# A four-stage kernel whose first stage issues its own input transfers, in place of a loading block

## The diff under test

The loading block is gone. Its transfers are issued, in the same order, by SyncE inside the block of the Mamba stage, and the fills of the two constants stand at the head of GpSimd's program there. The first part of `x` gets a semaphore of its own. VectorE waits for it, computes the statistics of the first sequence, then waits for all constants and does the setup; ScalarE waits for the constants too. GpSimd and TensorE wait for the setup as before.

```diff
     with nc.Block() as block:
+        @block.sync
+        def _(sp):
+            g["load"](sp)
         @block.vector
         def _(v):
+            def stats(i):
+                if i == 1:
+                    v.wait_ge(g["x_rest"], 16)
+                if i >= 1 and i <= 3:
+                    v.wait_ge(u_ready.sem, u_ready.at(i - 1))
+                for t in range(TL):
+                    v.bn_stats(BN[:, t, :], X[:, tokens(i, t), :]).then_inc(bn.sem, 1)
+                v.wait_ge(bn.sem, bn.at(i))
+                for t in range(TL):
+                    v.bn_aggr(AG[:, t, :], BN[:, t, :]).then_inc(ag_ready.sem, 1)
+
+            v.wait_ge(*g["x_first"])
+            stats(0)
+            v.wait_ge(*g["loaded"])
             v.tensor_scalar(conv_b, conv_b, 0.5, None, ALU.mult).then_inc(setup, 1)
...
             v.tensor_scalar(NEGA[:], NEGA[:], -1.0, None, ALU.mult).then_inc(setup, 1)
-            def stats(i):
...
-            pipeline(A_VECTOR_ORDER, dict(stats=stats, normalise=normalise, ...
+            pipeline(A_VECTOR_ORDER, dict(stats=lambda i: stats(i) if i else None, normalise=normalise, ...
         @block.gpsimd
         def _(p):
+            p.memset(mhalf[:], -0.5).then_inc(g["filled"], 1)
+            p.memset(g["magic"][:], -MAGIC).then_inc(g["filled"], 1)
+            p.wait_ge(g["filled"], 2)
             p.wait_ge(setup, 9)
...
         @block.scalar
         def _(a):
+            a.wait_ge(*g["loaded"])
             a.activation(NEGA[:], a_log, ACT.Exp).then_inc(a_exp, 1)
...
-        with nc.Block() as block:
-            @block.sync
-            def _(sp):
-                sp.dma_start(g["X"][:, 0:TL, :], xd[:, 0:TL, :]).then_inc(first, 16)
-                sp.dma_start(g["consts"][:], dram["consts"]).then_inc(first, 16)
-                for name in now[1:]:
-                    sp.dma_start(w[name][:], source(name)).then_inc(first, 16)
-                sp.dma_start(w["masks"][:], source("masks")).then_inc(g["masks_in"], 16)
-                sp.dma_start(g["X"][:, TL:NT, :], xd[:, TL:NT, :]).then_inc(g["x_rest"], 16)
-                for name in rest[1:]:
-                    sp.dma_start(w[name][:], source(name)).then_inc(later, 16)
-                sp.wait_ge(first, 16 * (1 + len(now)))
-            @block.gpsimd
-            def _(p):
-                p.memset(g["mhalf"][:], -0.5).then_inc(filled, 1)
-                p.memset(g["magic"][:], -MAGIC).then_inc(filled, 1)
-                p.wait_ge(filled, 2)
+        x_first = sem("x_first")
+        def load(sp):
+            sp.dma_start(g["X"][:, 0:TL, :], xd[:, 0:TL, :]).then_inc(x_first, 16)
+            sp.dma_start(g["consts"][:], dram["consts"]).then_inc(first, 16)
+            for name in now[1:]:
+                sp.dma_start(w[name][:], source(name)).then_inc(first, 16)
+            sp.dma_start(w["masks"][:], source("masks")).then_inc(g["masks_in"], 16)
+            sp.dma_start(g["X"][:, TL:NT, :], xd[:, TL:NT, :]).then_inc(g["x_rest"], 16)
+            for name in rest[1:]:
+                sp.dma_start(w[name][:], source(name)).then_inc(later, 16)
+        g["load"], g["x_first"], g["loaded"], g["filled"] = load, (x_first, 16), (first, 16 * len(now)), filled
```

More of the change, by code:

```diff
@@ L388, in add @@
                 last.then_inc(x_out[p].sem, 1)
-            pipeline(A_VECTOR_ORDER, dict(stats=stats, normalise=normalise, residual=residual, silu=silu,
+            pipeline(A_VECTOR_ORDER, dict(stats=lambda i: stats(i) if i else None, normalise=normalise, residual=residual, silu=silu,
                                           raw_step=raw_step, gate=gate, soften=soften, softened=softened,
```

## The computation

```python
x = x + _L0_attn_ref(_layernorm(x), ln_w, ln_b, in_proj_w, conv_w, conv_b, dt_bias, A_log, D, norm_w, out_proj_w)

def _L0_attn_ref(x, ...):
    mu = x.mean(-1, keepdims=True)
    var = ((x - mu) ** 2).mean(-1, keepdims=True)
    h = (x - mu) / jnp.sqrt(var + 1e-05) * ln_w + ln_b
    zxbcdt = h @ in_proj_w.T
    ...
    xBC = jax.nn.silu(conv)          # conv with conv_w, conv_b over xBC
    A = -jnp.exp(A_log)
    Y = _ssd(xs * dt[..., None], dt * A, Bm, Cm) + D[None, None, :, None] * xs
    y = y * jax.nn.silu(z)
    y = y * jax.lax.rsqrt(jnp.mean(y * y, -1, keepdims=True) + 1e-05) * norm_w
    return y @ out_proj_w.T + x
```

## Where the time went without the edit

| | |
|---|---|
| median of 3 runs | 1630.23 us (1625.28 to 1633.12) |
| profiled execution | 1626.39 us, its span 1624.6 us |
| granted TensorE clock, mean | 0.922 |
| PE busy | 1334.3 us (82%) |
| VectorE (DVE) busy | 1144.5 us (70%) |
| GpSimd (POOL) busy | 1099.4 us (68%) |
| ScalarE (ACT) busy | 906.0 us (56%) |
| DMA bytes in the first 40 us | 4.50 MB |

### Its profile

How to read it: one execution, slowest core, us unless ns; L and a number is a source line. 1 busy time by engine, 2 the same in 40 slices (tenths; PEclk the granted TensorE clock), 3 DMA queues, 4 the chain that set the end, 5 groups by cost and what they waited for, 6 DMA issues and landing times. The chain is left out here.

```text
span 1624.6 us, 37396 instructions
## 1 busy us (share of the span) xinstructions
PE 1334.3 (82%) x15421; PEld 920.8 (57%) x15421; DVE 1144.5 (70%) x2702; ACT 906.0 (56%) x1583; POOL 1099.4 (68%) x1116
## 2 busy tenths in 40 slices
PE   2688778456554699999995589999999999999986
PEld 1466566335443356666552366776667666676664
DVE  2888988578973678888751567777777777777753
ACT  2666656234443066777663456666666666666652
POOL 3888887168785356666533777777777777777750
PEclk9889989767787699999997899999999999999998
DMA  3000000000000111111102000000000000000000
GB/s 111 1 1 1 1 1 1 0 0 1 1 1 20 43 41 43 46 46 44 43 3 86 1 5 5 6 5 5 6 5 5 5 4 5 12 12 11 12 12 23
DMA packets 34652, 27.46 MB, mean 17 GB/s; under 512 B 14961, under 2 KB 32562, under 8 KB 34482
## 3 DMA queue, kind: packets, MB, share of 16 engines
q1 hardware_dynamic: 34482, 25.07, 4.9%
HBM read 8.02 MB, written 2.10 MB: 6 GB/s over the span
## 5 line engine op out<-in xcount | busy, mean ns | idle before, releaser
L2217 POOL TENSOR_TENSOR d_ss<-d_ss,mhalf 128x16 f32<-128x16 f32 x64 | 187.6, 2930 | 5.3
L1568 ACT ACTIVATE c_pt<-banks 128x512 f32<-128x512 f32 x256 | 140.0, 607 | 27.3 <-PE banks L1773 25.0
L2222 POOL TENSOR_TENSOR d_qa<-d_qa,d_qb 128x1024 f32<-128x1024 f32 x64 | 150.5, 2361 | 0.0
L2409 PE MATMUL banks<-d_wq,d_ht 128*128 128x512 f32 x256 | 128.2, 626 | 16.6 <-DVE d_qb L2098 9.8
L1669 PE MATMUL banks<-c_ks,c_qs 96*128 96x256 bf16 (+3 forms) x512 | 127.4, 319 | 9.0 <-DMA c_ks<-c_part 5.2
L1632 POOL TENSOR_SCALAR_AFFINE_SELECT c_pt<-c_pt 128x384 f32<-128x384 f32 x128 | 66.7, 521 | 96.3 <-ACT c_pt L1568 96.2
L433 POOL TENSOR_TENSOR a_yh<-a_yh,a_tp 128x511 f32<-128x511 f32 (+2 forms) x96 | 115.9, 1213 | 17.5 <-ACT a_tp L485 12.1
L2228 POOL TENSOR_TENSOR d_qn<-d_qa,d_ss 128x1024 f32<-128x1024 f32 x64 | 121.7, 1902 | 2.6 <-POOL d_qa L2222 0.4
L2294 ACT ACTIVATE d_sq<-banks 128x1024 f32<-128x1024 f32 x64 | 65.6, 1024 | 102.7 <-PE banks L2409 102.7
L2109 DVE TENSOR_REDUCE d_ss<-d_sq 128x16 f32<-128x1024 f32 x64 | 77.6, 1215 | 47.4 <-ACT d_sq L2294 47.4
L1773 PE MATMUL banks<-c_qs,c_ks 100*128 100x256 bf16 (+3 forms) x512 | 101.6, 303 | 8.2 <-DMA c_qs<-c_mhl 5.5
(11 more groups left out here) (296 smaller groups left out, 4227.1 us busy)
## 6 DMA issues: line engine op xcount, KB each, us to landing
c_qs<-c_part SPq DMA_DIRECT2D x96, 64.0 KB
c_ks<-c_part SPq DMA_DIRECT2D x192, 32.0 KB
out<-x SPq DMA_DIRECT2D x8, 256.0 KB, 2.6
d_hs<-y SPq DMA_DIRECT2D x64, 31.8 KB
d_w<-in_d_w SPq DMA_DIRECT2D x2, 857.0 KB, 6.3
d_wq<-in_d_wq SPq DMA_DIRECT2D x2, 832.0 KB, 6.3
c_qs<-c_mhl SPq DMA_DIRECT2D x64, 4.0 KB
d_hs<-y SPq DMA_DIRECT2D x48, 0.2 KB
```

The lines of the kernel that those rows point to most:

```text
L1568: last = a.activation(PT[:, slot, block_at:block_at + 512], banks[:, at, :], ACT.Exp)
L2217: p.tensor_tensor(SS[:, 2, t, :], SS[:, 1, t, :], g["mhalf"][:, 0:2 * H2], ALU.pow)\
L2222: p.tensor_tensor(QA[:, t % 2, :], QA[:, t % 2, :], QB[:, t % 2, :], ALU.add)\
L2409: last = pe.matmul(banks[:, at + c, :], HT[:, t * P:(t + 1) * P], wqkv(i, c))
```

## On the chip

New time over old: 0.9949, so faster.

| | before | after |
|---|---|---|
| median of 19 runs each | 1632.94 us (1625.28 to 1639.5) | 1624.61 us (1618.51 to 1629.06) |
| ratio | | 0.9949, 95% interval 0.9937 to 0.9961 |
| profiled execution, its span | 1626.39, 1624.6 us | 1620.77, 1619.0 us |
| granted TensorE clock, mean of the profiled execution | 0.922 | 0.917 |
| PE, DVE, ACT, POOL busy | 1334.3, 1144.5, 906.0, 1099.4 us | 1336.1, 1146.8, 906.1, 1101.7 us |

The account below looks back on a forecast made before the run. No engine was taken to bound the kernel where the change acts: all compute engines wait for the loading block's end. An earlier start gave 1630.2 - 7.2 = 1623.0 us, 8 times in 10 between 1617 and 1628.5.

Parts of the forecast that it names:

- this shift passes to the end whole: Everything behind GpSimd's deviation is a chain of waits on its start, so starting 7.2 us earlier should shorten the kernel by 7.2.
- the engines wait for SyncE's issuing, not for data: At the head, compute engines stand 13.6 us before the loading block's end, though Mamba data are there at about 7.4.
- The split into 6.1 us from the block and 1.2 us from the statistics: Of GpSimd's 7.2 us earlier start, 6.1 comes from the loading block's end and barrier, about 1.2 from statistics ahead of setup.
- ScalarE's table load stays inside the setup: In the Mamba stage's setup, ScalarE's table load and exponential stay inside, so setup keeps its 1.6 to 1.7 us.
- 9.4: Forecast start in us of GpSimd's deviation, the first step that everything follows, in place of 16.66.
- the second statistics have a microsecond to spare: VectorE's second statistics come at about 15.3 us, the rest of x lands at 14.2: no wait or a short one.
- The chances of 0.40 and 0.54: For the whole kernel's time: 0.40 for faster by over 0.5%, 0.54 for within that line.
- the granted clock could give the gain back: The shift changes how long, TensorE-heavy stages meet the granted clock and gives back more than 7 us, about 1632 us.

## Review

### Why the prediction was right, and which of its steps were off

**The main cause of the outcome.** The kernel is 8.3 us faster (6.4 to 10.3) because the first step that all others follow, GpSimd's work on the variance of the first sequence (the deviation), starts 7.61 us earlier, at 9.05 in place of 16.66 us, and 8.01 us earlier in a second pair of profiles. That this shift passes to the end whole, as the prediction said, holds within the few microseconds that the intervals leave. Three runs show it. The changed kernel with a delay on GpSimd that put this step back to 15.77 us took as long as the kernel before, ratio 1.0002 (0.9988 to 1.0015). With a longer delay, which put it 46.98 us behind the old start, the ratio was 1.0282 (1.0258 to 1.0306), where the shift alone asks for 1.0288. And with only the issues of the later weights moved out of the loading block the step started 5.63 us earlier and the ratio was 0.9955 (0.9933 to 0.9977).

**That the engines wait for SyncE's issuing, not for data: right, and three quarters of the earlier start.** The block ended at 13.6 us because SyncE issued weights of later stages until 13.1, one of which held it for 4.65 us, while the last constant that the first stage reads had landed at about 7.4. Moving only those issues, with the block kept, ended the block at 8.0 and gave 5.63 of the 7.61 us.

**The split into 6.1 us from the block and 1.2 us from the statistics: the second right, the first a little small.** With only the later weights moved, the deviation started at 11.03 in place of 16.66 us, 5.63 earlier. With the block dropped as well, but the statistics still behind setup, it started at 10.23, another 0.80. With the statistics ahead of setup it started at 9.05, another 1.18. So 6.43 stood where 6.1 was forecast (and 6.1 and 1.2 make 7.3, where the sum took 7.2). These parts are read from the starts; the times could not separate them.

**That ScalarE's table load stays inside the setup: wrong.** The forecast kept 1.6 to 1.7 us for setup because of it. With the block gone the load ran at 0.79 us, ahead of the wait for the constants; the exponential started with the constants at 7.53, and setup took 1.35 us (7.53 to 8.88) in place of 1.66 (13.63 to 15.29). With the block kept and only the later weights moved, the load still stood behind the block's end, at 7.96, and setup took 1.65 us (8.01 to 9.66). With the block dropped and the statistics still behind setup, setup began at 7.48 and took 1.36 us. So of the 0.80 us that dropping the block gave, about 0.5 is its end and 0.3 the load. This 0.3 us is most of why the step came at 9.05 and not at 9.4. The Trainium skill, on the page "ScalarE: Activation LUTs", section "What ACT_TABLE_LOAD costs", states about 1283 ns for a load; the trace agrees, with 1.28 us. It adds a drain of about 1380 ns for every switch to a different set; the measurement decides here: the exponential of the kernel before started at 14.88, right behind a load that ended at 14.87, and the next load at 15.10, right behind the exponential, which ended at 15.08, so no such drain shows.

**That the second statistics have a microsecond to spare: too wide.** The rest of `x`, issued at 4.85, took 9.9 us to land in the first profile of the changed kernel:

```profile
x<-in_x SPq DMA_DIRECT2D x1, 0.5 KB, 9.9
```

The row gives 0.5 KB, but by its shape in the kernel the transfer holds seven of the eight sequences, 1.8 MB. It was there at 14.75, and VectorE read it from 14.97 on, without a wait that the trace shows. In the second profile it took 9.3 us, to 14.15, and was read from 14.79 on. So 0.2 and 0.6 us were left, where the prediction had one, and a start half a microsecond earlier could have met this transfer.

**The time: right, in part by luck.** Forecast were 1623.0 us and a change of 0.44%, measured 1624.61 and 0.51%. Two misses partly cancel in the time: the level of before had been read from three runs as 1630.2 and is 1632.9 over nineteen, 2.7 higher, and the gain is 8.3 us in place of 7.2. The chances of 0.40 and 0.54 left open on which side of half a per cent the change would fall, and the interval, 0.39 to 0.63%, leaves it open too.

**That the granted clock could give the gain back: not so, though the first pair of profiles looks like it.** In that pair the Mamba stage took 5.2 us longer after the change (227.2 us at a mean granted clock of 0.86, against 222.0 at 0.92, over the same 863 matmuls). But a second profile of the unchanged kernel took 227.1 us at 0.86 for the same work, and the changed kernel with its start delayed by 7 or 55 us took 229.1 and 229.5: a late start does not make the stage quick. The medians of 19 runs each average over this scatter, and by them the gain of 8.3 us (6.4 to 10.3) leaves little to be given back, at most 1.6 of a shift of 7.6 to 8.0 us.

### What to carry to other kernels

A block that ends for all engines together ends with the slowest of them, and an engine that only issues transfers is one of them (here it held the others until 13.6 us). So issue what the next stage reads first, let the rest be issued beside the work, and put each wait ahead of the reader. The Trainium skill says it for transfers, on the page "DMA: Bandwidth & Descriptors", section "Rules for kernel authors": issue early, compute, and wait on the semaphore late; the trace agrees, with the statistics done by 5.2 us while the last constants landed at 7.5. And a gain of half a per cent is shown by a start that moves, read in the trace, and by a delay that takes it away again, rather than by the spans of two profiles: two of one and the same kernel lay 5 us apart here over the same work.

### What the runs showed of the hardware beyond what was expected

- Issuing is not always short. Most transfers took SyncE 0.33 to 0.49 us to issue, the rest of `x` (1.8 MB) 0.90; but `b_w`, 560 KB right behind it, took 4.65 us, 5.34 in the changed kernel, and 3.38 when it was issued 2 us later. Size alone does not do it: `rotary`, 512 KB, took 0.36 us a little later in the same queue. What exactly held `b_w` was not tried.
- The small power on GpSimd (128x4) takes 1.04 us alone; in a row of 56 of them one ends every 0.98 us.
- Over the same work, the granted clock of TensorE fell from 2.4 to 1.2 GHz at other moments in each execution of one program: in the kernel before, its mean from 20 to 40 us was 1.00 in one profile and 0.77 in the other, and over the 863 matmuls 0.92 and 0.86.
